# Four graph layers on 2048 nodes: the gated layer's new state turned to node-major form by transposing DMAs

### What is the reference?

```python
# L2: gated layer on the normalised state, N = 2048 nodes, 256 features, N_STEPS = 5
Af = A.astype(prop_state.dtype)
AfT = Af.T
state = prop_state
for _ in range(N_STEPS):
    s_in = state @ in_W.T + in_b
    s_out = state @ out_W.T + out_b
    a_in = Af @ s_in
    a_out = AfT @ s_out
    a = jnp.concatenate([a_in, a_out, state], axis=-1)
    r = jax.nn.sigmoid(a @ r_W.T + r_b)
    z = jax.nn.sigmoid(a @ z_W.T + z_b)
    joined = jnp.concatenate([a_in, a_out, r * state], axis=-1)
    h_hat = jnp.tanh(joined @ h_W.T + h_b)
    state = (1.0 - z) * state + z * h_hat
out = jnp.tanh(state @ o1_W.T + o1_b) @ o2_W.T + o2_b
```

### What does the change do?

`turn`, `keep` and their places between gates and sums go. The SP queue, once the sums of the step are over and a block's new state is complete, issues four DMAs with `transpose=True` for the block, each of them 128 x 512 fp16 of `st` into four 128 x 128 tiles of `sp_`. They signal one semaphore for each block, and TensorE waits for it before it does that block's four tiles of the next step's sums of block 0.

```diff
--- before.py
+++ after.py
@@ -1346,13 +1346,12 @@
     gate_done, gate_read = sem("gate_done"), sem("gate_read")
     s_made, p_made, rs_high, rs_low, d_made, e_made, new_made, st_high, st_low = (
         sem(n) for n in ("s_made", "p_made", "rs_high", "rs_low", "d_made", "e_made", "new_made", "st_high", "st_low"))
-    turned, sp_kept = sem("turned"), sem("sp_kept")
+    sp_kept = [sem(f"sp_kept{j}") for j in range(NC)]
     o_made, t_made, t_high, t_low, y_summed, y_made, x_made = (
         sem(n) for n in ("o_made", "t_made", "t_high", "t_low", "y_summed", "y_made", "x_made"))
     CB, GB, TB = 2 * FT, 4, 7
 
 
-    TURNS = ({}, {}, {1: (0, 0), 2: (0, 1), 3: (1, 0)}, {0: (1, 1), 2: (2, 0), 3: (2, 1)})
     HB = (TB, 0)
 
     def sync(sp):
@@ -1360,6 +1359,14 @@
         sp.dma_start(o1_bias, dram["L2_o1bcol"]).then_inc(b_loaded, 16)
         sp.wait_ge(after.bias_kept, 1)
         sp.dma_start(o2_bias, dram["L2_o2b"].partition_broadcast(P)).then_inc(b_loaded, 16)
+        for s in range(STEPS - 1):
+            for j in range(NC):
+                sp.wait_ge(summed, CB * NC * (s + 1))
+                sp.wait_ge(st_high, FT * (NC * s + j + 1))
+                sp.wait_ge(st_low, FT * (NC * s + j + 1) + 1)
+                for k in range(2 * FT):
+                    sp.dma_start(sp_[:, 4 * j:4 * j + 4, k * P:(k + 1) * P], st[:, k, j * CH:(j + 1) * CH],
+                                 transpose=True).then_inc(sp_kept[j], 16)
 
     def tensor(pe):
         def passes(sem, value):
@@ -1409,19 +1416,6 @@
             for g in range(4, GT):
                 factor(g, [2 * FT, 2 * FT + 1], False, True).then_inc(gate_done, 1)
 
-        def turn(s, j, half):
-
-            passes(st_low, FT * (NC * s + j + 1) + 1)
-            passes(st_high, FT * (NC * s + j + 1))
-
-            passes(sp_kept, 2 * (NC * s + j) + half + 1)
-            for q in range(2):
-                t = j * (CH // P) + 2 * half + q
-                for k in range(4):
-                    mm = nc.tensor.transpose(c.bank16(TB)[:, (4 * q + k) * P:(4 * q + k + 1) * P],
-                                             st[:, k, t * P:(t + 1) * P], c.ident[:, :])
-            mm.then_inc(turned, 1)
-
         def next_sums(s, j):
             passes(x_low, CB * (NC * s + j))
             sums_of(j, list(range(NT)))
@@ -1431,21 +1425,16 @@
                 if j + 1 < NC:
                     next_sums(s, j + 1)
                 if more or j < NC - 1:
-                    gates(s, j, {g: (lambda h=h: turn(s, *h)) for g, h in TURNS[j].items()} if more else None)
+                    gates(s, j)
                 else:
                     gates(s, j, {0: lambda: hidden(0, 0), 1: lambda: hidden(0, 1),
                                  2: lambda: hidden(1, 0), 3: lambda: hidden(1, 1)})
             if more:
 
                 passes(x_low, CB * NC * (s + 1))
-                passes(sp_kept, 2 * (NC * s + 3) + 1)
-                sums_of(0, list(range(0, 10)))
-                turn(s, 3, 0)
-                sums_of(0, [10, 11])
-                turn(s, 3, 1)
-                sums_of(0, [12, 13])
-                passes(sp_kept, 2 * NC * (s + 1) + 1)
-                sums_of(0, [14, 15])
+                for j in range(NC):
+                    passes(sp_kept[j], 16 * 2 * FT * (s + 1))
+                    sums_of(0, list(range(4 * j, 4 * j + 4)))
 
 
         def hidden(j, g):
@@ -1587,7 +1576,6 @@
     def scalar(act):
         act.wait_ge(biases, 1)
         act.sem_inc(gate_read, 3)
-        act.sem_inc(sp_kept, 1)
 
         def high_parts(s, j):
             for b in range(CB):
@@ -1623,25 +1611,17 @@
                 act.wait_ge(new_made, at + k + 1)
                 nc.scalar.activation(st[:, k, j * CH:(j + 1) * CH], s32[:, k, :], ACT.Copy).then_inc(st_high, 1)
 
-        def keep(s, j, half):
-            act.wait_ge(turned, 2 * (NC * s + j) + half + 1)
-            t = j * (CH // P) + 2 * half
-            nc.scalar.activation(sp_[:, t:t + 2, :].rearrange("p t n -> p (t n)"), c.bank16(TB),
-                                 ACT.Copy).then_inc(sp_kept, 1)
-
         def step(s, more):
             for j in range(NC):
                 if j + 1 < NC:
                     high_parts(s, j + 1)
                 if more or j < NC - 1:
-                    update(s, j, after={g: (lambda h=h: keep(s, *h)) for g, h in TURNS[j].items()} if more else None)
+                    update(s, j)
                 else:
                     update(s, j, hidden_early, {0: lambda: hidden(0, 0), 1: lambda: hidden(0, 1),
                                                 2: lambda: hidden(1, 0), 3: lambda: hidden(1, 1)},
                            lambda: (hidden(2, 0), hidden(2, 1)))
             if more:
-                keep(s, 3, 0)
-                keep(s, 3, 1)
                 high_parts(s + 1, 0)
 
         def hidden(j, g):
```

### Where does the old version spend its time?

One profiled execution on the slowest core, in us unless ns is written; L12 is line 12 of the kernel. 1 busy time (PEld: TensorE's weight loads), 2 busy tenths in 40 slices (PEclk: granted clock), 3 DMA queues, 4 the chain that ended last, 5 costly groups with the idle time before them and its releaser, 6 DMA issues. The chain is left out here.

```text
span 2078.0 us, 35269 instructions
## 1 busy us (share of the span) xinstructions
PE 1812.7 (87%) x14464; PEld 996.9 (48%) x14464; DVE 1028.8 (50%) x1783; ACT 869.0 (42%) x897; POOL 349.2 (17%) x81
## 2 busy tenths in 40 slices
PE   5369999699999999999999999999999477777776
PEld 4249898355444444444444444444444234444444
DVE  5779987846122212221222112221223879999997
ACT  5639984411111311132112211221113348888887
POOL 2000000000000000000000000000000008999996
PEclk9579999799999999999999999999999689999999
DMA  8411110001000000000000000000000050000000
GB/s 308 168 76 43 44 43 3 24 0 71 1 1 1 1 1 1 1 1 1 1 1 1 1 1 1 1 1 1 1 1 0 16 122 4 9 5 5 8 5 8
DMA packets 17264, 50.74 MB, mean 24 GB/s; under 512 B 3688, under 2 KB 11496, under 8 KB 13800
## 3 DMA queue, kind: packets, MB, share of 16 engines
q1 hardware_dynamic: 17136, 48.85, 7.0%
HBM read 36.91 MB, written 5.64 MB: 20 GB/s over the span
## 5 line engine op out<-in xcount | busy, mean ns | idle before, releaser
L988 PE MATMUL psum<-arena 128*128 128x512 fp8e4 x2816 | 614.8, 380 | 8.1 <-DVE arena L1508 7.5
L1394 PE MATMUL psum<-arena 128*128 128x512 f16 x2160 | 487.0, 380 | 0.0
L988 PEld LDWEIGHTS psum<-arena 128*128 128x128 f16 x2816 | 274.9, 98 | 339.3 <-issue 11.7
L1949 DVE CUSTOM_DVE_ANT_0 arena<-psum,arena 128x1024 f32<-128x1024 f32 x256 | 313.4, 1252 | 29.1 <-issue 23.1
L1394 PEld LDWEIGHTS psum<-arena 128*128 128x128 f16 x2160 | 201.5, 98 | 253.7 <-issue 27.1
L1996 POOL TENSOR_SCALAR arena<-arena 128x2048 uint8<-128x2048 f32 x48 | 260.8, 5440 | 90.5 <-DVE arena L1949 90.4
L1508 DVE SCALAR_TENSOR_TENSOR arena<-psum,arena 128x512 f16<-128x512 f32 x80 | 55.3, 692 | 436.2 <-ACT arena L1595 436.2
L481 POOL PARTITION_ALL_REDUCE scales<-scales x5 | 1.8, 359 | 1556.9 <-DVE scales L463 1556.9
L1604 ACT ACTIVATE arena<-psum,arena,scales 128x512 f32<-128x512 f32 x120 | 93.3, 777 | 368.6 <-PE psum L1394 368.6
L1839 PE MATMUL psum<-arena 128*128 128x512 f16 x512 | 154.8, 390 | 94.1 <-DVE arena L1949 89.3
L689 PE MATMUL psum<-arena 128*128 128x132 f16 x2048 | 190.3, 221 | 13.4 <-DVE arena L802 7.3
(11 more groups left out here) (205 smaller groups left out, 1682.2 us busy)
## 6 DMA issues: line engine op xcount, KB each, us to landing
arena<-in_adj_dram SPq DMA_DIRECT2D x16, 1024.0 KB, 6.8
arena<-s_rows_dram SPq DMA_DIRECT2D x8, 1024.0 KB, 4.9
arena<-arena SPq DMA_DIRECT2D x48, 128.0 KB, 2.3
parts_dram<-arena SPq DMA_DIRECT2D x1, 3392.0 KB, 9.5
arena<-parts_dram SPq DMA_DIRECT2D x1, 3392.0 KB, 10.8
arena<-in_L_WgT_dram SPq DMA_DIRECT2D x1, 2304.0 KB, 14.8
arena<-in_x_dram SPq DMA_DIRECT2D x1, 2048.0 KB, 10.5
out_dram<-arena SPq DMA_DIRECT2D x16, 128.0 KB, 1.7
```

The costliest lines, as they stand in the source:

```text
L988: mm = nc.tensor.matmul(c.psum[:, bank, :], values[:, j, k * P:(k + 1) * P], moving[b // FT][:, j, chunk * CH:(chunk + 1) * CH], start=(j ...
L1394: mm = nc.tensor.matmul(bank, mp[b][:, k, g * P:(g + 1) * P], mov, start=False, stop=(last and n == total))
L1949: nc.vector.tensor_tensor_reduce(scores[:, k % 4, at], c.psum[:, 2 * half:2 * half + 2, :].rearrange("p b n -> p (b n)"), mask[:, (k // H) ...
```

### How long did it take before?

| | before |
|---|---|
| median of 3 runs | 2080.38 us (2079.23 to 2080.53) |
| the profiled execution: its time, its span | 2079.8 us, 2078.0 us |
| mean granted TensorE clock | 0.956 |
| PE busy in the span | 1812.7 us (87%) |
| PE, DVE and ACT busy from 830 to 1060 us, inside the gated layer | 228.50, 50.31 and 47.58 us of 230 |
| transposes for the new state (line 1421), count | 256 |
| evacuations of them (line 1629), count and mean | 32, 1015 ns |
| neighbour sums in the gated layer (line 988) and gates (line 1394), mean of one matmul | 379 and 380 ns |

### What did the forecast say?

TensorE was taken to set the time, busy for 228.50 of 230 us in the gated layer. From 2080.4 us, 14.4 us for 32 turns came off, with the added DMAs hidden: 2066 us, range 2063 to 2090 us.

### Faster or slower?

Faster: a run takes 0.72% less time than it did.

| | before | after |
|---|---|---|
| median (4 runs each) | 2079.81 us | 2064.95 us |
| lowest to highest | 2078.85 to 2080.53 us | 2063.72 to 2066.18 us |
| the profiled execution: its time, its span | 2079.8, 2078.0 us | 2064.5, 2062.6 us |
| mean granted TensorE clock | 0.956 | 0.956 |
| PE busy in the span | 1812.7 us | 1797.6 us |

The kernel became faster: the ratio is 0.9928, with a 95% interval of 0.9912 to 0.9944, which is 14.9 us, between 12 and 18.

The account below looks back on a forecast made before the run.

Parts of the forecast that it names:

- a turn of eight transposes: Between two gates on TensorE: each turn costs 0.45 us; removing 32 of them saves 14.4 us.
- ScalarE does not count: Gated layer: ScalarE has about 180 us to spare, so removing its 32 evacuations does not shorten the kernel.
- The transfers stay hidden: Step's last block: four transposing DMAs fit in 15.4 us, 3.9 us each, before its sums need them.
- a bound of 9.2 us: Last block: four DMAs strictly one after another, each at a plain 128 KB copy's 2.3 us.
- room for 1.6 times the cost: Last block: transfer stays hidden even if transposing DMAs cost 1.6 times plain copies.
- the break-even of 4.75 us for each: Last block's four DMAs: at 4.75 us each, about twice a plain copy, the change gains nothing.
- The way to the other side: Last block: 6 us DMAs take 24 us, idling TensorE 8.6 us a step, giving 2100 us; slower had chance 0.25.
- The prediction's formula for such a case: Late last block: TensorE's idle time in each of four steps, 8.6 us, makes 34.4 us in all.

### Why was the prediction right?

**The main cause.** The kernel is faster because TensorE, which is busy for 228.5 of 230 us within the gated layer, no longer does 256 transposes. With the transposes put back on TensorE alone, unread and with nothing waiting for them, the kernel took 2080.59 us, as long as before; the layer from first to last gate took 1035.0 us in both and 1020.7 us after the change. The prediction sized a turn of eight transposes at 0.45 us from the distance of two gates' starts with and without one (4.76 against 4.31 us). 32 of them were to make 14.4 us; the layer lost 14.3 us, and the medians are 14.9 us apart.

**ScalarE does not count.** The prediction put at nothing the 32 evacuations of 1.0 us each that leave ScalarE. With those put back alone the kernel took 2066.23 us (2064.63 to 2067.01), where the changed one takes 2064.95 us (2063.72 to 2066.18), and the layer from first to last gate took the same 1020.7 us.

**The transfers stay hidden.** The prediction had 15.4 us between the completion of the state of a step's last block of 512 nodes and its first use, and a bound of 9.2 us for four DMAs from plain copies of the same size that land in 2.3 us. The trace after has 15.4 us between completion, 727.6 us, and first use, about 743.0 us (722.32 plus 96 matmuls at 0.216). A transposing DMA lands in 2.5 us; the four overlap, follow one another at 1.28 us, and the last lands at about 734.0 us (727.70 plus 3 x 1.28 plus 2.5), 9 us early. With each DMA started only after the one before had landed, as the bound assumed, the kernel took 2065.16 us in a single execution, and the layer the same 1020.7 us. That a transposing DMA costs about what a plain one does was not known beforehand, as the kernel before has none: that part was a bet, covered by room for 1.6 times the cost, and the break-even of 4.75 us for each was not approached.

**The way to the other side** was a transposing DMA of 6 us, four of which, one after another, would be late for the last block's sums. It was nowhere near: one costs 2.5 us alone and 1.28 us in a row. But such a wait does cost what it seems, and more. With the last block cut into 16 DMAs in place of four, the same bytes took 20.25 us to issue, TensorE waited 6.0 us in each of four steps, and the kernel took 2097.2 us, slower than before. The prediction's formula for such a case, idle time times four, left one term out: after each pause the matmuls ran for a while at the lower clock, which added 8.1 us to 24.1 us of waiting. Its break-even stands at a wait of 3.6 us a step; whether so short a wait lowers the clock, and the break-even with it, no run shows.

Nothing is open about the main cause. That the 0.6 us between 14.3 in the layer and 14.9 in the medians is noise was not tested; the kernels' runs spread by 2 us.

### What carries over to other kernels?

Where an engine works without a pause, price what leaves it by the distance of starts around it, with and without it, and not by its listed length: 8 transposes are listed with 0.61 us and cost 0.45. Before work moves to DMAs, find the one transfer with the least room, from the completion of its data to their first use, and compare the room with the issue time of all its DMAs: here each cost the queue 1.27 us whether it carried 32 or 128 KB, so few large ones fit in the room and many small ones didn't. And a stall of TensorE costs more than its length when the clock falls after it: four of 6 us cost 32 us here, not 24.

### What did the hardware show that was not expected?

A transposing DMA of 128 x 512 fp16 within on-chip memory landed in 2.5 us, only 0.2 us after a plain copy of 128 KB, and one of 128 x 128 in 2.3 us. Issued in a row they stood 1.28 us apart, so that 128 KB in 1.28 us, about 102 GB/s, was the rate of the queue. Of the windows of 2 us over such rows in the first step of the changed kernel, cut at even microseconds, these are the fullest over the first two blocks and over the last:

```profile
676.00:678.00 2.00, 2.00 (x11) 0.94 (x10) 0.61 (x1) 0.00 (x0) 0.00 (x0) 1.00 0.64 130
...
730.00:732.00 2.00, 2.00 (x11) 0.88 (x9) 0.00 (x0) 0.00 (x0) 0.00 (x0) 1.00 0.57 116
```

The 16 DMA engines were busy for 0.64 and 0.57 of them. With 32 KB in each DMA the distance was the same, 1.27 us, at a share of only 0.13 (742 to 748 us of that kernel). So the rate was set by the issuing and not by the bytes. The page "DMA: Bandwidth & Descriptors" of the Trainium skill gives 261 GB/s, measured on one kernel, as the effective rate of transposing DMAs in "Latency and other measured facts"; the highest over 2 us here was 130 GB/s, in the first line. Its advice in "Rules for kernel authors" to join small transfers agrees with the 16 DMAs of 32 KB, which took four times as long to issue as the four of 128 KB.

After TensorE had stood for 6 us, the granted clock was 0.50 to 0.57 of full speed in the 2 to 5 us behind the pause, and 32 matmuls took 8.4 to 10.0 us in place of 7.07. The pauses of 1.5 us at each change of step left it at 1.00.
